# A two-layer attention and expert kernel: weight splits, a bias matmul and a norm moved to other places, and two down steps back in fp32

### What is the reference?

```python
x = x + xattn0(layernorm(x), ctx, ctx, mask, wq, bq, wo, bo)   # 16 heads of 8; q, k and v all through wq
x = x + ffn0(layernorm(x))       # 32 routed experts of inner width 64, top 6 by groups, and one shared
x = x + xattn1(layernorm(x), layernorm(ctx), Wq, Wkv, Wo, bo)  # 16 heads of 64, 32 keys, clip to +-11
x = x + ffn1(layernorm(x))       # 4 live experts of inner width 704, top 2

def ffn(xf):                     # both blocks, in outline
    comb = weights_of_the_chosen_experts(xf @ gate_w.T)
    h = silu(xf @ w_gate[e]) * (xf @ w_up[e])
    return sum(comb[:, e] * (h @ w_down[e]) for e in experts)
```

### What does the change do?

`FLOAT_STEPS` takes in all nine down steps of the first layer, so that its down weights need no halves, and no `hid_hi` and `hid_lo` are made there. GpSimd scales the second gate chunk ahead of the norm `f0`, and takes the low halves of two gate chunks of the second layer from VectorE. ScalarE makes the high halves of the second layer's up chunks 0 to 3 after `y_t` and no longer before it. In the first attention TensorE adds the query bias before it turns the rows, VectorE multiplies each query tile ahead of turning the keys, and the norm of the context rows with its turn moves behind the scores. In the second attention the third turn of probabilities stands ahead of the first values.

```diff
-FLOAT_STEPS = (0, 1, 2, 3, 6, 7, 8, STEPS - 1)
+FLOAT_STEPS = tuple(range(STEPS0)) + (STEPS - 1,)
-CHUNKS = [[..., [(8, 12)]],
+CHUNKS = [[..., []],
-        LO_ENGINE = [["PPDP", "PPPP", "P"], ["DDDDD", "DDDPP", "PPDDD"]]
+        LO_ENGINE = [["PPDP", "PPPP", ""], ["DDDPP", "DDDPP", "PPDDD"]]
...
 # TensorE
             spread_keys(0)
-            warm(2, acc_ps[:, 0:TOK])
+            pe.wait_ge(kp_done, 1)
+            pe.wait_ge(ld_rows, 16)
+            pe.wait_ge(pool_consts, 3)
+            for t in range(TILES):
+                pe.matmul(q_bank[t], rows_sb[:, 2 * P:3 * P], ones_row[:, 0:P], start=True, stop=False)
...
             turn_rows("q0", q_turn_bank)
             spread_keys(1)
-            pe.wait_ge(kp_done, 1)
-            pe.wait_ge(ld_rows, 16)
-            pe.wait_ge(pool_consts, 3)
-            for t in range(TILES):
-                pe.matmul(q_bank[t], rows_sb[:, 2 * P:3 * P], ones_row[:, 0:P], start=True, stop=False)
...
-            pe.wait_ge(xn_of["ctx"], 1)
-            pe.transpose(acc_ps[:, 0:KEYS], xn["ctx"]...)          # was behind the scores
-            pe.wait_ge(xnt_done["ctx"], 1)                         # was ahead of warm(2)
+            pe.wait_ge(xn_of["ctx"], 1)
+            pe.transpose(acc_ps[:, 0:KEYS], xn["ctx"]...)          # now ahead of turn_attended(0)
...
             turn1(0)
             turn1(1)
+            rows_before(1)
+            turn1(2)
             values1(0)
-            turn1(2)
-            rows_before(1)
             turn1(3)
...
 # ScalarE
-            act.wait_ge(xnt_mm["ctx"], 1)                          # ctxn_t: from ahead of exponentials(0)
-            act.activation(ctxn_t[:, :], ...)
+            act.wait_ge(xnt_mm["ctx"], 1)                          # to behind o_t
+            act.activation(ctxn_t[:, :], ...)
-            after_hidden = {1: [(0, 2, 0)], 2: [(1, 0, 0)], 3: [(1, 0, 1), (1, 0, 2)], 4: [(1, 0, 3)], 5: [(1, 0, 4)], 6: [(1, 1, 0)], 7: [(1, 1, 1), (1, 1, 2), (1, 1, 3)]}
+            after_hidden = {2: [(1, 0, 0)], 3: [(1, 0, 1), (1, 0, 2)], 4: [(1, 0, 3)], 5: [(1, 0, 4)]}
...
                 act.activation(y_t[:, tok], acc_ps[:, tok], ACT.Copy, scale=YSCALE).then_inc(y_done, 1)
+            for c in range(4):
+                split_high(1, 1, c)
             act.wait_ge(fold_k_mm, 1)
...
 # VectorE
-            norm_rows("ctx", 0, ctx1[:, :], KEYS)                  # now behind turn_probs(1)
-            turn_keys(0)
             for t in range(TILES):
                 dve.wait_ge(query_mm, t + 1)
                 dve.tensor_tensor(q_t[...], q_bank[t]..., group_mask..., ALU.mult).then_inc(query_dve, 1)
-            turn_keys(1)
+                turn_keys(t)
...
-            after_hidden = {4: [(1, 0, 0)], 5: [(1, 0, 1)], 6: [(1, 0, 2)], 7: [(1, 0, 3)], 8: [(1, 0, 4)]}
+            after_hidden = {6: [(1, 0, 0)], 8: [(1, 0, 1), (1, 0, 2)]}
...
 # GpSimd
             split_low(pool, 0, 0, 0, wlo_pool)
+            scale_weights(pool, 0, 0, 1)
             inverse_sigma("f0")
+            less_high(pool, 0, 0, 1, wlo_pool)
...
-            for chunk in ((0, 0, 1), (0, 0, 3), (0, 1, 0), (0, 1, 1), (0, 1, 2), (0, 1, 3), (0, 2, 0)):
+            for chunk in ((0, 0, 3), (0, 1, 0), (0, 1, 1), (0, 1, 2), (0, 1, 3)):
                 split_low(pool, *chunk, wlo_pool)
-            for n in range(STEPS0):
-                hidden_low(n)
+            split_low(pool, 1, 0, 3, wlo_pool)
+            split_low(pool, 1, 0, 4, wlo_pool)
```

More of the change, by code:

```diff
@@ L71 @@
 LATE_AT, LATE_N = columns(("ident", P), ("mask", P), ("out_t", P), ("gates", E0 + E1), ("bias0", E0))
-CHUNKS = [[[(0, 4), (4, 8), (8, 12), (12, 17)], [(0, 4), (4, 8), (8, 12), (12, 17)], [(8, 12)]],
+CHUNKS = [[[(0, 4), (4, 8), (8, 12), (12, 17)], [(0, 4), (4, 8), (8, 12), (12, 17)], []],
           [[(0, 4), (4, 8), (8, 12), (12, 17), (17, 22)], [(0, 4), (4, 8), (8, 12), (12, 17), (17, 22)],
@@ L239, in build_program @@
         xnt_done = {n: sem(f"xnt_done_{n}") for n in ("q0", "l1", "ctx")}
-        kp_mm, kp_done, spread_done, keys_mm, kblock_done, vkeys_done, vblock_done, bias_done = (
-            sem(n) for n in ("kp_mm", "kp_done", "spread_done", "keys_mm", "kblock_done", "vkeys_done", "vblock_done", "bias_done"))
+        kp_mm, kp_done, spread_done, keys_mm, kblock_done, vkeys_done, vblock_done = (
+            sem(n) for n in ("kp_mm", "kp_done", "spread_done", "keys_mm", "kblock_done", "vkeys_done", "vblock_done"))
         query_mm, query_dve, glo_scaled = sem("query_mm"), sem("query_dve"), sem("glo_scaled")
@@ L453, in _ @@
                 mm.then_inc(score_mm, 1)
-            pe.wait_ge(xn_of["ctx"], 1)
-            pe.transpose(acc_ps[:, 0:KEYS], xn["ctx"][0:KEYS, 0, :], ident[0:KEYS, 0:KEYS]).then_inc(xnt_mm["ctx"], 1)
             pe.wait_ge(ld_first, 16)
@@ L481, in turn_attended @@
                 pe.transpose(turn_bank[t], o_rows[:, t, :], ident).then_inc(o_turned, 1)
+            pe.wait_ge(xn_of["ctx"], 1)
+            pe.transpose(acc_ps[:, 0:KEYS], xn["ctx"][0:KEYS, 0, :], ident[0:KEYS, 0:KEYS]).then_inc(xnt_mm["ctx"], 1)
             turn_attended(0)
@@ L779, in _ @@
                 split_high(0, 0, c)
-            act.wait_ge(xnt_mm["ctx"], 1)
-            act.activation(ctxn_t[:, :], acc_ps[:, 0:KEYS], ACT.Identity, bias=ln_c_b, scale=ln_c_w).then_inc(xnt_done["ctx"], 1)
             def exponentials(u):
@@ L798, in _ @@
                 act.activation(o_t[:, t, :], (m_ps[:, 2, 0:P], m_ps[:, 0, 0:P])[t], ACT.Copy).then_inc(o_t_done, 1)
+            act.wait_ge(xnt_mm["ctx"], 1)
+            act.activation(ctxn_t[:, :], acc_ps[:, 0:KEYS], ACT.Identity, bias=ln_c_b, scale=ln_c_w).then_inc(xnt_done["ctx"], 1)
             load_table(ACT.Silu)
@@ L1005, in _ @@
             turn_probs(1)
+            norm_rows("ctx", 0, ctx1[:, :], KEYS)
             turn_probs(2)
@@ L1062, in in_groups @@
                 return tile.rearrange("p t (g e) -> p t g e", e=E0 // GROUPS0)
-            dve.wait_ge(bias_done, 1)
+            dve.wait_ge(pool_consts, 7)
             dve.wait_ge(logit_done[0], 1)
@@ L1282, in _ @@
             pool.wait_ge(ld_late, 16)
-            pool.tensor_tensor(bias_half[:, :], bias0, minus_half[:, 0:1].broadcast_to((P, E0)), ALU.subtract).then_inc(bias_done, 1)
+            pool.tensor_tensor(bias_half[:, :], bias0, minus_half[:, 0:1].broadcast_to((P, E0)), ALU.subtract).then_inc(pool_consts, 1)
             pool.wait_ge(vkeys_done, 2)
```

### Where does the old version spend its time?

The page is one execution under the profiler, slowest core; times in us unless marked ns, Lnnn a source line. Parts: engine busy times, 40 slices in busy tenths (PEclk is TensorE's granted clock), DMA queues, the critical chain, the costliest instruction groups (busy, mean ns, idle before and its releaser), DMA issues.

```text
span 89.0 us, 2363 instructions; the slowest of 8 cores (88.1 to 89.0 us)
## 1 busy us (share of the span) xinstructions
PE 78.6 (88%) x625; PEld 58.2 (65%) x625; DVE 59.1 (66%) x177; ACT 53.2 (60%) x113; POOL 53.3 (60%) x63
## 2 busy tenths in 40 slices
PE   2999797688986999999979798996999999999980
PEld 1358674434764987886769366942968877778950
DVE  2186988783775499999906568755558869965510
ACT  3319665485799599191280465697778595855400
POOL 6033267908999999965003017039999687699910
PEclk9999999999999999999999999999999999999999
DMA  0878999999998100098098000000000000000001
GB/s 0 227 169 202 330 311 314 318 321 333 374 316 334 62 0 0 0 288 334 36 314 334 0 0 0 0 0 7 0 0 4 4 7 0 0 0 0 7 0 59
DMA packets 3102, 11.14 MB, mean 125 GB/s; under 512 B 489, under 2 KB 1042, under 8 KB 2578
## 3 DMA queue, kind: packets, MB, share of 16 engines
q1 hardware_dynamic: 2946, 10.84, 38.0%
q10 hardware_dynamic: 144, 0.15, 0.5%
HBM read 10.86 MB, written 0.13 MB: 124 GB/s over the span
## 4 chain that ended last, share of the span: by engine, by line
PE 45%; POOL 18%; issue 9%; DMA 9%; DVE 9%; ACT 6%; DVEq 0%; POOLq 0%; ACTq 0%; SPq 0%
DMA w_raw<-w_up 9%; POOL w0lo L336 7%; POOL w_raw L329 7%; PE acc_ps L398 5%; PE up_ps L559 4%; PE up_ps L561 3%; PE up_ps L560 3%; PE acc_ps L594 2%; PE acc_ps L596 2%; PE acc_ps L595 2%; DVE probs L983 2%; ACT kblock L772 2%; PE gate_ps L531 2%; PE up_ps L675 2%; POOL rstd_f L1267 2%
## 5 line engine op out<-in xcount | busy, mean ns | idle before, releaser
L1309 POOL TENSOR_TENSOR hid_lo<-wkv_sb,hid_hi 128x512 f16<-128x512 f32 x12 | 14.6, 1237 | 3.1 <-ACT hid_hi L820 3.1
L329 POOL TENSOR_TENSOR w_raw<-w_raw,weight_scale 128x512 f32<-128x512 f32 (+1 forms) x12 | 13.6, 1131 | 0.0
L820 ACT ACTIVATE hid_hi<-wkv_sb 128x512 f16<-128x512 f32 x12 | 7.5, 628 | 7.1 <-DVE wkv_sb L1146 5.0
L756 ACT ACTIVATE w1hi<-w_raw 128x512 f16<-128x512 f32 (+1 forms) x15 | 8.9, 643 | 3.5 <-DMA w_raw<-w_up 3.5
L336 POOL TENSOR_TENSOR w0lo<-w_raw,w0hi 128x512 f16<-128x512 f32 (+1 forms) x8 | 9.8, 1221 | 1.1
L1146 DVE SCALAR_TENSOR_TENSOR wkv_sb<-up_ps,silu 128x512 f32<-128x512 f32 (+1 forms) x12 | 7.9, 664 | 3.4 <-PE up_ps L561 3.1
L398 PE MATMUL acc_ps<-zeros 128*128 128x512 f16 (+1 forms) x31 | 9.7, 440 | 0.0
L317 DVE SCALAR_TENSOR_TENSOR w1lo<-w_raw,w1hi 128x512 f16<-128x512 f32 (+1 forms) x11 | 8.5, 778 | 0.0
L586 PE MATMUL acc_ps<-wkv_sb,w_raw 128*128 128x256 f32 x30 | 7.8, 387 | 0.0
L812 ACT ACTIVATE silu<-gate_ps 128x512 f32<-128x512 f32 (+1 forms) x11 | 6.2, 575 | 1.5 <-PE gate_ps L535 1.5
L756 ACT ACTIVATE w0hi<-w_raw 128x512 f16<-128x512 f32 (+1 forms) x9 | 5.8, 647 | 1.2 <-DMA w_raw<-w_gate 0.9
(11 more groups left out here) (289 smaller groups left out, 215.8 us busy)
## 6 DMA issues: line engine op xcount, KB each, us to landing
w_raw<-w_gate SPq DMA_DIRECT2D x1, 1408.0 KB, 18.6
w_raw<-w_up SPq DMA_DIRECT2D x1, 1408.0 KB, 8.1
w_raw<-w_down SPq DMA_DIRECT2D x1, 1408.0 KB, 7.3
wkv_sb<-wkv SPq DMA_DIRECT2D x1, 1024.0 KB, 10.0
w_raw<-w_gate SPq DMA_DIRECT2D x3, 256.0 KB, 6.7
w_raw<-w_up SPq DMA_DIRECT2D x1, 576.0 KB, 12.4
w_raw<-w_down SPq DMA_DIRECT2D x1, 576.0 KB, 14.1
w_raw<-w_up SPq DMA_DIRECT2D x2, 256.0 KB, 11.5
```

The costliest lines, as they stand in the source:

```text
L329: engine.tensor_tensor(raw[:, cols], raw[:, cols], weight_scale[:, :].broadcast_to((P, cols.stop - cols.start)), ALU.mult).then_inc(scaled, 1)
L756: act.activation(hi[:, which, cols], raw[which][:, cols], ACT.Copy, scale=SW).then_inc(whi_done[layer][which], 1)
L820: act.activation(hid_hi[:, n % RING, :], hid[:, n % RING, :], ACT.Copy).then_inc(hi_done, 1)
L1309: pool.tensor_tensor(hid_lo[:, n % RING, :], hid[:, n % RING, :], hid_hi[:, n % RING, :], ALU.subtract).then_inc(lo_done, 1)
```

### How long did it take before?

| what | value |
| --- | --- |
| time, median of 3 runs | 91.29 us (90.72 to 91.37) |
| the profiled execution | 90.66 us, of which its span is 89.0 us |
| TensorE matmul busy | 78.6 us (88%) |
| VectorE, ScalarE, GpSimd busy | 59.1, 53.2, 53.3 us |
| chain that ended last | PE 45%, POOL 18%, DMA 9%, DVE 9%, ACT 6%, issue 9% |
| first attention | to 18.9 us (last output matmul L487 starts at 18.61) |
| first expert stage | TensorE works on it from 22.78 to about 45.3 us |
| second attention | to about 58 us, then the second expert stage to the end |
| one down step in fp16 halves | six matmuls, the first at 41.49, the next step's at 42.14 us |

### What happened to the run time?

New time over old: 0.9928, so faster.

| | before | after |
| --- | --- | --- |
| time, median of 20 runs | 91.02 us | 90.31 us |
| ratio, after to before | | 0.9928 (95% interval 0.9908 to 0.9947) |
| span of the slowest core in the profiled run | 89.0 us | 88.5 us |
| first gate matmul, lowest to highest of the cores | 22.39 to 22.95 us | 22.61 to 23.96 us |

The kernel is faster, clear of noise, but by 0.65 us (0.72% of 91.02) and not by 2.3, and 90.31 us lies above the forecast range. Before, the median of 20 runs was also 0.27 us under the median of three that the forecast started from.

A forecast was written before the change was run, and what follows sets the result against it. TensorE works almost without a gap through the first expert stage; gains lie in its start and end waits. 0.85 + 0.7 - 0.4 + 0.3 + 0.6 + 0.5 = 2.5 us, 2.3 kept: 89.0 us, range 88.2 to 90.2.

The forecast's parts named there:

- The other steps: After the first attention's 0.85 us: GpSimd scaling 0.7, down steps -0.4 and +0.3, `y_t` 0.6, turn of probabilities 0.5 us.
- First step: Start, first attention: bias matmuls replace idle fillers, norm and key turn move behind; query 0.9 us earlier, 0.85 us gained.
- Second step: GpSimd: a 1.03 us scaling moves into idle time ahead of the norm; TensorE's 0.69 us first-up-step wait goes, 0.7 gained.
- Third step: Down steps: float costs TensorE 0.86 us against 0.65 in halves; two steps add 0.4 us, fewer VectorE splits return 0.3.
- small waits: Down steps: VectorE loses splits between its hidden tiles, which returns 0.3 us.
- fourth: ScalarE: `y_t` no longer behind four splits that waited for a load, 0.6 us; splits (2.3 us) fit ahead of `fold_k`.
- The third turn of probabilities: Second attention: the turn that waited 0.76 us for TensorE comes sooner and gives 0.5 us.
- The second expert stage: Second expert stage: TensorE's own work, should not change.

### Why the forecast of 2.3 us became 0.65 us

The forecast was wrong in size: it saw the right side, but 90.31 us lies outside 88.2 to 90.2.

**The main cause: the new order of the first attention. It was to give 0.85 us; it gave nothing on an undisturbed core and made single cores late, and the metric is the slowest of eight.** On an undisturbed core the first gate matmul came 0.16 us later and not 0.85 us earlier, which is 1.0 us of the 1.65 us that are missing. The other steps were to give 1.7 us together and gave 1.24. The rest was lost between the cores. The median core went from 88.6 us (13 runs) to 87.5 us (18 runs), but the slowest core of a run, 0.47 us above the median core before, was 1.11 us above it after.

Two disturbances widened that distance. With TensorE idle for 1.19 us ahead of the attention's value matmuls instead of 0.59, the granted clock fell to half until about 22 us, which cost 1.3 us where it was traced. With a gap of 1.19 us, 23 of 168 cores had a mean clock of 0.96 (21 of 144 in the kernel as changed); with 0.59 us, 3 of 176; with four more fillers that left 0.33 us, none of 56. A shorter halving, at 0.98, came with either of the longer gaps (13 of 168 and 18 of 176) and with the filled one on none of 56. And with the bias matmuls ahead of the turn of the rows, a core whose TensorE was still at its slower level at 6.7 us went through them and all that followed 1.3 us late (first gate matmul at 23.96 instead of 22.62 us). The second weighs more: in 15 of 18 runs a core at full clock was the slowest or level with it.

With four more fillers in the gap and the bias matmuls back in their old place, the rest of the change kept, neither appeared on 32 cores. The kernel took 89.04 us, a ratio of 0.9826 to before, against 0.9928 for the change as made. The filler alone gave 0.9856 (with luck, since fewer cores than usual started late), the place of the bias matmuls alone 0.9878. That the gap brings the long halving is shown. In the traces it struck only cores that had also paused for 0.35 to 0.50 us at about 6 us, and why is not tested. That bias matmuls in that place bring the late starts is likely: cores at full clock ended within 88.0 to 89.2 us before and within 86.8 to 87.8 us with them back in their old place, but within 86.9 to 89.0 us with them in the new one. What holds the clock down on such a core stays open.

**First step, the attention, forecast 0.85 us: failed.** It took the bias matmuls for a free exchange with fillers. They take 0.64 us, the fillers 0.21, and the turn of the rows that they now stand ahead of is itself on the way to the query product. The first query tile came 0.12 us earlier and not 0.9, and the first gate matmul of an undisturbed core 0.16 us later. Some was lost on the way: from the first row maximum to the second the new order takes 1.27 us and the old one 1.04, which no view explains, and the moved context turn (0.17 us of TensorE) now stands directly ahead of the turn of the output rows. With the whole first attention put back as it was, and the rest of the change kept, the kernel took 90.15 us, ratio 0.9931: the same time, although VectorE and GpSimd then met on every core and cost 0.57 us (below). Its first gate matmul stood at 22.29 to 22.74 us, no later than with the new order (22.61 to 23.96 us).

**Second step, one scaling moved into GpSimd's idle time, 0.7 us: right.** The wait at the first up step (0.67 us on core 5) is gone. From the first gate matmul to the first up step's second matmul, core 5 took 5.70 us before (22.46 to 28.16) and 4.86 after (22.62 to 27.48): 0.84 us less.

**Third step, two more down steps in fp32, 0.4 us dearer and 0.3 returned by small waits; and fourth, the copy `y_t` of the last sums no longer behind four splits, 0.6 us: the sum was overrated.** From that second up matmul to `y_t`, core 5 went from 17.06 to 16.93 us: 0.13 us gained where 0.5 was forecast. The term of 0.6 us was read from one core: in the profiled execution of before, only core 2, the one on the page, had `y_t` late behind the splits (17.58 us from the same matmul). The other seven showed 17.06 or 17.07, and on core 5 `y_t` waited 0.67 us for TensorE itself. How the 0.13 us divides among the terms no run separates. The four splits did fit ahead of the next copy, `fold_k`, which still waited 0.36 us for TensorE.

**The third turn of probabilities ahead of the first values, 0.5 us: it gave half.** From `y_t` to the end of the attention's values it gave 0.27 us. One wait of 0.76 us became two, of 0.21 and 0.34.

**The second expert stage should not change: right for most cores,** not for those where VectorE's low halves of the weighted rows (`xclo`) started just behind a scaling of GpSimd and took 2.55 us instead of 1.61. This struck two of eight cores with the change as made and all eight with the whole first attention as before, and cost 0.57 us at the end where it was measured.

On an undisturbed core the terms add up: -0.16 + 0.84 + 0.13 + 0.27 = 1.1 us, which is 88.3 to 87.2 us on core 5. The rest of the way from 1.1 to 0.65 us is the slowest core. The 0.64 us by which its distance from the median core grew would leave 0.5 us; that difference stays open, and the 13 runs before were made apart from the runs after.

### What carries over to other kernels?

With eight cores and the slowest as the metric, read a term on several cores before it enters a sum: here 0.6 us stood on one core of eight and on no other. A filler matmul is not free space: what replaces it must be as short if it stands ahead of work on the critical path, and whatever shortens the work ahead of a wait on TensorE also lengthens its idle gap, so refill the gap and look at the granted clock of every core. When a whole stage moves by a microsecond, look where two engines now start their SBUF instructions within a tenth of each other.

### What did the runs show of the hardware that was not expected?

- An idle gap of 1.19 us between two filler matmuls and the values was followed by half the clock (0.50) for some 7 us, with a mean of 0.961 on 21 of 144 cores; with 0.33 us there, on none of 56. Most cores with the same 1.19 us gap kept 1.00.
- In six profiled executions all five cores at half the clock had paused for 0.35 to 0.49 us ahead of their first key matmul, at about 6 us, and had a gap of 0.5 us or more later. Four cores with such a pause and the later gap filled, and all 39 without a pause of that length, kept 1.00.
- On two cores whose record says 1.00 throughout the first 10 us, the same pair of matmuls takes 0.79 us on one and 0.48 us on the other, and the same four fillers 1.06 and 0.60 us.
- Two `xclo` instructions of VectorE take 1.61 us if they start 0.03 us ahead of GpSimd's tensor_tensor, and 2.56 us if 0.05 us behind it.
